# A vision tower on one core: the first layer's experts scatter into two accumulators instead of one

## The chip, the cores and the metric

The kernel runs on one NeuronCore of a Trainium2 chip. The time is device microseconds (us) of one execution of the whole program. Each kernel is executed several times and the median counts.

## What is computed

64 images of 3x96x96 are cut into 36 patches of 16x16 each; with a class token that is 37 tokens per image, 2,368 in all, of width 256. Then come two layers. Each is attention within an image followed by a mixture of experts, with a residual and a layer norm after both:

```python
h = tok(x)                                   # patch embedding, class token, positions
h = layernorm(h + attn0(h))                  # 16 heads, a band of 64 to both sides (wider than 37 tokens)
h = layernorm(h + ffn0(h))                   # shared expert + 8 routed experts, top 2, 512 hidden, silu gate
h = layernorm(h + attn1(h))                  # 8 heads, low-rank q, k and v
h = layernorm(h + ffn1(h))                   # 8 routed experts, top 2, 1024 hidden, gelu
```

In ffn0 each token's result is the shared expert's output plus, for its two best experts, a weight times the expert's output. A residual is added and the sum is normalised by the next stage.

## The kernel before, in words

The program is a row of stages, with a barrier of all engines between them: build_attention0 (0 to 317 us), build_routing for layer 0, build_experts for layer 0 (399 to 763 us), build_attention1 (763 to 1017 us), build_routing and build_experts for layer 1, and build_final_norm. Between stages the tokens lie in DRAM tensors of 2,496 rows (2,368 tokens and 128 dummy rows) by 256 floats: x1, sum0, x3 and sum1. Every matrix product is made of three fp16 products (high and low halves), hence the pairs of tiles called _hl. In the profile the names are shortened: e_ are tiles of the experts, a_ of the attentions, sum is sum0 or sum1, x is x1 or x3 (or the tile x of a stage).

**Routing.** After it has planned which token goes to which slot, the stage copies the stage's input rows into the sum (sum<-x, L692), so that the experts only add to them. That is the residual.

**Experts.** Tokens are handled in tiles of 128 slots: first 19 tiles of the shared expert, then at least 3 tiles for each routed expert, 64 in layer 0, rounded up to an even number. Tile T goes through these steps:
- POOL gathers 128 rows of x1 by an indirect DMA into the single tile x (gather, L1122). It does so four tiles ahead (LAG = 4) in its program, and before each gather it waits until PE has turned the rows of the tile before.
- PE turns x into psX (turn, L1024) in the middle of its work on tile T-1. ACT and DVE copy it to xt_hl as two halves.
- PE multiplies by the first weights (L1043, 48 matmuls of 128x128 in layer 0), ACT and DVE apply silu and the gate, PE multiplies by the second weights (second, L1015, 12 matmuls), one tile later.
- DVE scales the result by the slot's weight into y, which has two buffers (weigh_rows, L1186). It waits until the scatter of tile T-2, which read that buffer, has landed.
- POOL scatters y to the rows of the sum by an indirect DMA that adds in DRAM (scatter, L1131). Two tiles can hold the same token, and an add that overlaps another one on the same row can be lost. So before it issues a scatter, POOL waits until the one before has landed: the wait on the semaphore "scattered" at L1128.

POOL's program is one queue: gather T+4, scatter T, gather T+5, scatter T+1, and so on, with a small copy of row numbers after each (L1115). SP loads the next expert's weights in four pieces as the halves of the last ones have been made (L995), and in the end of layer 0's stage the resident inputs of the second attention.

**Attention.** Both attentions handle pairs of images (32 of them), 74 tokens each, in a software pipeline written out by hand. run_steps calls one step function for each engine; in it, a part with skew k works on pair (step - k). Every engine runs the parts of a step in the order of its program, so a part that waits holds all behind it on that engine. In the second attention:
- SP loads 2 x 37 rows of sum0 into one of four buffers of x (L1355, skew 0), after h2 of the pair four before is done, and stores 2 x 37 rows of the result to x3 (L1360, skew 7). In SP's program the store of a step comes after its load, and it waits for h3.
- DVE takes the statistics of x (L1662, skew 0), POOL raises the variance to -1/2 (L1567), ACT normalises x into h2 (L1509, skew 1). The pairs then go through turning, latents, queries, scores, softmax, mixing, output and a second norm (skews 2 to 7). POOL adds a bias to h2 (L1557), makes the second norm's factor (L1562) and a low half (L1571).

In the first attention's stage SP first loads the weights, sets the dummy rows of x1 to zero (L209), loads the resident inputs of routing (L84), and then, step by step, the patches (L216) and the stores of rows to x1 (L221).

Of the kernel before, what the change touches and what calls it, by code (L numbers as in the profile page):

```python
# [18 lines left out]
D = 256  # L19
# [97 lines left out]
def build_attention0(nc, io, x1, later):  # L117
# [7 lines left out]
    with ExitStack() as ctx:  # L125
# [72 lines left out]
        def _(sp):  # L198
# [10 lines left out]
            sp.dma_start(x1[TOKENS:ROWS, :], io["zero_rows"]).then_inc(S("dummy_out"), 16)  # L209

# [16 lines left out]
            sp.wait_ge(S("later_in"), loaded)  # L227
            sp.wait_ge(S("dummy_out"), 16)
# [680 lines left out]
def build_experts(nc, io, res, x_rows, acc_rows, plan, layer, later=None):  # L909
# [15 lines left out]
    with ExitStack() as ctx:  # L925
# [185 lines left out]
        def _(pool):  # L1111
# [27 lines left out]
            for s in range(2):  # L1139
                gather(s + LAG, s)  # L1140
                scatter(s, s)
# [9 lines left out]
        def _(dve):  # L1151
# [22 lines left out]
            def weigh_rows(T, b):  # L1174
# [8 lines left out]
                if not (isinstance(T, int) and T < 2):  # L1183
                    dve.wait_ge(S("scattered"), (T - 1) * 16)
# [75 lines left out]
def build_attention1(nc, io, res, acc_rows, x3):  # L1260
# [12 lines left out]
    with ExitStack() as ctx:  # L1273
# [22 lines left out]
        x = sb("x", [128, 4, D])  # L1296
# [44 lines left out]
        run = lambda eng, body: run_steps(eng, PAIRS, 7, body)  # L1341
# [3 lines left out]
        def _(sp):  # L1345
# [22 lines left out]
        def _(pe):  # L1368
# [21 lines left out]
            def turn(st):  # L1390
                p, b, _, b4 = st.item(2)
# [7 lines left out]
            def latents(st):  # L1399
                p, b, _, _ = st.item(2)  # L1400
# [7 lines left out]
            def queries(st):  # L1408
                p, b, _, _ = st.item(3)
# [9 lines left out]
            def scores(st):  # L1419
                p, b, _, b4 = st.item(4)  # L1420
# [10 lines left out]
            def transpose_probs(st):  # L1431
                p, b, _, _ = st.item(5)
# [8 lines left out]
            def mix(st):  # L1441
                p, b, _, b4 = st.item(5)
# [12 lines left out]
            def output(st):  # L1455
                p, b, _, _ = st.item(6)
# [5 lines left out]
            def step(st):  # L1462
                if st.active(4):
                    scores(st)
                if st.active(6):
                    output(st)
                if st.active(2):
                    turn(st)
                if st.active(5):
                    transpose_probs(st)  # L1470
                if st.active(3):
                    queries(st)
                if st.active(5):
                    mix(st)
                if st.active(2):
# [5 lines left out]
        def _(act):  # L1481
# [6 lines left out]
            def step(st):  # L1488
                if st.active(6):
                    p, b, _, _ = st.item(6)  # L1490
# [4 lines left out]
                if st.active(3):  # L1495
                    p, b, _, b4 = st.item(3)
# [7 lines left out]
                if st.active(1):  # L1504
                    p, b, _, b4 = st.item(1)
# [3 lines left out]
                    nc.scalar.activation(h2[:, b4], x[:, b4], ACT.Identity, scale=rstd[:, 0:1], bias=shift[:, 0:1]).then_inc(S("h2"), 1)  # L1509
                if st.active(7):  # L1510
                    p, b, hp, _ = st.item(7)
# [3 lines left out]
                if st.active(4):  # L1515
                    p, b, _, _ = st.item(4)
                    act.wait_ge(S("shifted"), p + 1)
                    nc.scalar.activation(prob[:, b], prob[:, b], ACT.Exp, scale=1.0 / (QS * WS * (DK + DR) ** 0.5)).then_inc(S("exp"), 1)
                if st.active(2):
                    p, b, _, b4 = st.item(2)  # L1520
# [3 lines left out]
                if st.active(5):  # L1524
                    p, b, _, _ = st.item(5)
# [4 lines left out]
                if st.active(3):  # L1530
                    p, b, _, _ = st.item(3)
# [4 lines left out]
                if st.active(4):  # L1536
                    p, b, _, _ = st.item(4)
# [7 lines left out]
        def _(pool):  # L1545
# [4 lines left out]
            def step(st):  # L1550
                if st.active(4):
                    p, b, _, b4 = st.item(4)
# [5 lines left out]
                if st.active(6):  # L1558
                    p, b, _, _ = st.item(6)
# [3 lines left out]
                if st.active(0):  # L1563
                    p, b, _, b4 = st.item(0)
# [3 lines left out]
                if st.active(4):  # L1568
                    p, b, _, _ = st.item(4)
# [6 lines left out]
        def _(dve):  # L1576
# [29 lines left out]
            def step(st):  # L1606
                if st.active(6):
                    p, b, _, _ = st.item(6)
# [4 lines left out]
                if st.active(3):  # L1613
                    p, b, _, b4 = st.item(3)
# [4 lines left out]
                if st.active(1):  # L1619
                    p, _, _, _ = st.item(1)  # L1620
# [3 lines left out]
                if st.active(7):  # L1624
                    p, _, _, _ = st.item(7)
# [3 lines left out]
                if st.active(4):  # L1629
                    p, b, _, _ = st.item(4)  # L1630
# [5 lines left out]
                if st.active(6):  # L1636
                    p, b, hp, b4 = st.item(6)
# [4 lines left out]
                if st.active(2):  # L1642
                    p, b, _, b4 = st.item(2)
                    dve.wait_ge(S("ht_high"), p + 1)
                    nc.vector.tensor_tensor(ht_hl[:, b, 1], psX[:], ht_hl[:, b, 0], ALU.subtract).then_inc(S("ht_low"), 1)
                if st.active(6):
# [245 lines left out]
```

## Time and profile before

| | us |
|---|---|
| median of 3 runs | 1386.07 |
| lowest and highest | 1382.38, 1386.48 |
| the profiled execution: time | 1382.75 |
| the profiled execution: span of the trace | 1380.9 |
| busy: PE, DVE, ACT, POOL | 1027.0, 907.0, 729.0, 712.2 |
| mean granted PE clock | 0.801 |

The span goes from the first to the last instruction; the time includes what lies around it. PE is TensorE's matmul queue, PEld its weight loads, DVE the vector engine, ACT the scalar engine, POOL the GpSimd engine, SP the sync engine and SPq its queue of DMA issues. A granted clock of 1.0 is 2.4 GHz and 0.5 is 1.2 GHz. "Idle before <-X" names what ended the wait of an engine as inferred from the semaphores.

### The profile page before, as it was taken

Reading aid. Unit: us, or ns where it says so; the run is one execution under the profiler, and the core shown is the slowest. Engines: PE = TensorE matmul, PEld = TensorE weight load, DVE = VectorE, ACT = ScalarE, POOL = GpSimd, SP = SyncE. Lnnn points to the kernel's source line nnn. Section 1 sums busy time; section 2 is a strip of 40 time slices with the busy share of each in tenths; the row PEclk is TensorE's granted clock in tenths of the full one; section 3 lists DMA queues with packets and bytes.
Section 4 is the critical chain, followed back from the end, with each engine's and each line's share of the span. In section 5 each row is a group of like instructions: output and inputs, shape, how many; then the busy total and the mean of one; then the engine's idle time right before and its main releaser. Section 6 shows DMA issues by size and latency. Waiting matters only on the chain. (4 is left out here: it accounts for less than half of the span.)

```text
span 1380.9 us, 48480 instructions
## 1 busy us (share of the span) xinstructions
PE 1027.0 (74%) x16920; PEld 922.9 (67%) x16920; DVE 907.0 (66%) x2998; ACT 729.0 (53%) x2060; POOL 712.2 (52%) x1098
## 2 busy tenths in 40 slices
PE   3888888864539977888883488888845399999970
PEld 3777777754528877777773377777735298989960
DVE  4888888864945554546552577777839487766643
ACT  3666666652633433434441376666636387766641
POOL 5777777750726655656565233333306145555652
PEclk9999999875569999999997555555555599999995
DMA  3011111105023334335533000000041256343225
GB/s 111 21 37 34 34 34 34 28 14 195 1 84 73 56 88 92 75 70 139 144 55 50 20 18 25 21 22 21 19 159 59 78 169 173 82 110 78 53 47 152
DMA packets 62719, 95.85 MB, mean 69 GB/s; under 512 B 10606, under 2 KB 46928, under 8 KB 61968
## 3 DMA queue, kind: packets, MB, share of 16 engines
q1 hardware_dynamic: 41872, 65.55, 14.9%
q0 software_dynamic: 20736, 28.85, 12.1%
q8 instruction: 66, 1.08, 0.3%
q14 instruction: 45, 0.37, 0.1%
HBM read 73.20 MB, written 26.54 MB: 72 GB/s over the span
## 5 line engine op out<-in xcount | busy, mean ns | idle before, releaser
L1043 PE MATMUL e_psH<-e_xt_hl,e_w_hl 128*128 128x128 f16 x4992 | 321.4, 222 | 4.2 <-DVE e_xt_hl L1193 4.0
L1043 PEld LDWEIGHTS e_psH<-e_xt_hl,e_w_hl 128*128 128x128 f16 x4992 | 303.8, 100 | 10.0 <-issue 4.1
L1131 POOL DMA_INDIRECT sum<-e_y,e_y_rows x106 | 178.4, 1683 | 140.2 <-DVE e_y L1186 94.0
L1015 PE MATMUL e_psY<-e_w_hl,e_hid_hl 128*128 128x256 f16 x1740 | 208.8, 274 | 2.5 <-DVE e_y L1186 1.7
L1122 POOL DMA_INDIRECT e_x<-x,e_idx x114 | 122.3, 1073 | 128.3 <-PE e_psX L1024 64.2
L1015 PEld LDWEIGHTS e_psY<-e_w_hl,e_hid_hl 128*128 128x128 f16 x1740 | 166.8, 98 | 21.3 <-issue 1.9
L1214 DVE TENSOR_TENSOR e_hid_hl<-e_hidden,e_hid_hl 128x256 f16<-128x256 f32 x290 | 122.1, 424 | 21.2 <-ACT e_hid_hl L1084 17.9
L1193 DVE TENSOR_TENSOR e_xt_hl<-e_psX,e_xt_hl 128x256 f16<-128x256 f32 x106 | 45.0, 424 | 135.4 <-ACT e_xt_hl L1071 135.3
L1099 ACT ACTIVATE e_hidden<-e_psH,e_b 128x128 f32<-128x128 f32 x328 | 100.5, 376 | 56.0 <-PE e_psH L1043 54.5
L1071 ACT ACTIVATE e_xt_hl<-e_psX 128x256 f16<-128x256 f32 x106 | 41.2, 388 | 157.5 <-PE e_psH L1043 128.2
L1024 PE MATMUL e_psX<-routing_eye,e_x 128*128 128x128 f32 x212 | 45.8, 299 | 103.5 <-DMA e_x<-x,e_idx 103.4
L1084 ACT ACTIVATE e_hid_hl<-e_hidden 128x256 f16<-128x256 f32 x208 | 86.5, 424 | 25.5 <-PE e_psY L1015 20.7
L1024 PEld LDWEIGHTS e_psX<-routing_eye,e_x 128*128 128x128 f32 x212 | 21.9, 144 | 115.0 <-DMA e_x<-x,e_idx 114.7
L1562 POOL TENSOR_TENSOR a_rstd<-a_var_eps,a_half_power 128x1 f32<-128x1 f32 x32 | 17.6, 551 | 138.7 <-DVE a_var_eps L1666 138.7
L1115 POOL COPY e_y_rows<-plan_rows 128x1 int32 (+1 forms) x108 | 86.9, 805 | 0.0
L774 POOL TENSOR_SCALAR r_in_lane_p<-routing_lane,r_lane_f 128x128 f16<-128x128 f16 x56 | 48.6, 886 | 56.5 <-DVE r_lane_neg L846 56.5
L1093 ACT ACTIVATE e_gate<-e_psH 128x256 f32<-128x256 f32 x126 | 47.7, 378 | 46.1 <-PE e_psH L1043 46.1
L1186 DVE TENSOR_SCALAR e_y<-e_psY,e_slot_w 128x256 f32 (+1 forms) x63 | 30.5, 484 | 61.4 <-DMA sum<-e_y,e_y_rows 56.4
L239 PE MATMUL a_psEQK<-a_x_hl,a_w_emb 128*128 128x72 f16 x1152 | 56.7, 222 | 17.2 <-POOL a_x_hl L470 16.0
L239 PEld LDWEIGHTS a_psEQK<-a_x_hl,a_w_emb 128*128 128x128 f16 x1152 | 53.5, 116 | 17.8 <-issue 17.7
L1171 DVE SCALAR_TENSOR_TENSOR e_w_hl<-plan_w_stage,e_w_hl 128x512 f16<-128x512 f32 (+1 forms) x88 | 64.0, 782 | 0.3 <-ACT e_w_hl L1066 0.3
L1223 DVE TENSOR_TENSOR e_hidden<-e_psH,e_gate 128x256 f32<-128x256 f32 x126 | 53.3, 423 | 12.6 <-ACT e_gate L1093 11.8
(269 smaller groups left out, 2530.6 us busy)
## 6 DMA issues: line engine op xcount, KB each, us to landing
plan_w_stage<-experts SPq DMA_DIRECT2D x56, 256.0 KB
plan_w_stage<-experts SPq DMA_DIRECT2D x32, 384.0 KB
a_x_in<-patches SPq DMA_DIRECT2D x32, 216.0 KB
sum<-x SPq DMA_DIRECT2D x2, 2496.0 KB
x<-a_h SPq DMA_DIRECT2D x128, 37.0 KB
r_x<-x SPq DMA_DIRECT2D x6, 640.0 KB
a_x<-sum SPq DMA_DIRECT2D x64, 37.0 KB
plan_w_stage<-experts SPq DMA_DIRECT2D x1, 2048.0 KB
```

Of the source, the lines that this page charges most:

```text
L239: ins = nc.tensor.matmul(out, left[0](a, c), right[0](b, c), start=first and n == 0, stop=last and n == len(todo) - 1)
L1015: ins = nc.tensor.matmul(psY[:], hid_hl[:, a, m], down_w(b, z, m), start=m == 0 and (a, z) == (0, 0), stop=m == HC - 1 and a == 1)
L1024: ins = nc.tensor.transpose(psX[:, c], x[:, c * 128:(c + 1) * 128], eye[:])
L1043: ins = nc.tensor.matmul(psH[k % NB][:, z, mm], up_w(b, a, z, c, 2 * k + mm), xt_hl[:, r, c], start=i == 0, stop=i == 3 * DC - 1)
L1084: nc.scalar.activation(hid_hl[:, 0, 2 * k:2 * k + 2], hidden[:, 2 * k:2 * k + 2], ACT.Copy).then_inc(S("hid_high_act"), 1)
L1099: ins = nc.scalar.activation(hidden[:, m], psH[k % NB][:, 0, mm], ACT.Gelu, scale=1.0 / WS, bias=b1[:, b, m:m + 1])
L1115: nc.gpsimd.tensor_copy(out, plan.rows[:, bass.ds(T, 1)]).then_inc(S(sem), 1)
L1122: nc.gpsimd.indirect_dma_start(out=x[:], out_offset=None, in_=x_rows, in_offset=bass.IndirectOffsetOnAxis(ap=idx[:, b:b + 1], axis=0)).the ...
L1131: nc.gpsimd.indirect_dma_start(out=acc_rows, out_offset=bass.IndirectOffsetOnAxis(ap=y_rows[:, b:b + 1], axis=0), in_=y[:, b], in_offset=N ...
L1171: nc.vector.scalar_tensor_tensor(w_hl[:, 1 - b, 1, piece(k)], w_stage[:, piece(k)], WS, w_hl[:, 1 - b, 0, piece(k)], ALU.mult, ALU.subtrac ...
L1214: nc.vector.tensor_tensor(hid_hl[:, 1, part], hidden[:, part], hid_hl[:, 0, part], ALU.subtract).then_inc(S("hid_low"), 1)
L1223: nc.vector.tensor_tensor(hidden[:, part], psH[k % NB][:, 1], gate[:, part], ALU.mult).then_inc(S("hid"), 1)
```

## The change

sum0 gets a companion, more0, of the same size, which is set to zero. In layer 0, even tiles scatter into sum0 and odd tiles into more0; each has a semaphore of its own, and the wait for the scatter before stands behind the issue of the next (free_rows), together with an increment of y_free, on which DVE now waits. In layer 1 both names are the same tensor, and the wait stays ahead of the issue. The first attention's SP program zeroes more0 in 20 DMAs. The second attention loads both sums, POOL adds them with a new part of skew 1, and all later parts have their skews raised by two: the statistics from 0 to 2, h2 from 1 to 3, the store from 7 to 9.

```diff
@@ build_attention0, SP
             sp.dma_start(x1[TOKENS:ROWS, :], io["zero_rows"]).then_inc(S("dummy_out"), 16)
+            for r in range(0, ROWS, DUMMY):
+                n = min(DUMMY, ROWS - r)
+                sp.dma_start(second_sum[r:r + n, :], io["zero_rows"][0:n]).then_inc(S("second_sum"), 16)
...
+            sp.wait_ge(S("second_sum"), -(-ROWS // DUMMY) * 16)
@@ build_experts, POOL
-            def scatter(T, b):
+            def free_rows(T, even, b):
 
-                wait_alone(pool, S, "scattered", T * 16)
+                if not (isinstance(T, int) and T == 0):
+                    pool.wait_ge(S(f"scattered{1 - b}"), even * 8 + (16 if b else 0))
+                    pool.sem_inc(S("y_free"), 1)
+
+            def scatter(T, even, b):
+
                 wait_alone(pool, S, "y_rows", T + 1)
                 wait_alone(pool, S, "y", T + 1)
-                nc.gpsimd.indirect_dma_start(out=acc_rows, out_offset=bass.IndirectOffsetOnAxis(ap=y_rows[:, b:b + 1], axis=0), in_=y[:, b],
-                                             in_offset=None, compute_op=ALU.add).then_inc(S("scattered"), 16)
+                if sums[0] is sums[1]:
+                    free_rows(T, even, b)
+                nc.gpsimd.indirect_dma_start(out=sums[b], out_offset=bass.IndirectOffsetOnAxis(ap=y_rows[:, b:b + 1], axis=0), in_=y[:, b],
+                                             in_offset=None, compute_op=ALU.add).then_inc(S(f"scattered{b}"), 16)
+                if sums[0] is not sums[1]:
+                    free_rows(T, even, b)
                 row_numbers(y_rows[:, 1 - b:2 - b], T + 1, "y_rows")
...
             with pool.Fori(2, end, 2) as s:
                 for b in range(2):
                     gather(s + LAG + b, b)
-                    scatter(s + b, b)
-            pool.wait_ge(S("scattered"), end * 16)
+                    scatter(s + b, s, b)
+            for b in range(2):
+                pool.wait_ge(S(f"scattered{b}"), end * 8)
@@ build_experts, DVE
                 if not (isinstance(T, int) and T < 2):
-                    dve.wait_ge(S("scattered"), (T - 1) * 16)
+                    dve.wait_ge(S("y_free"), T - 1)
@@ build_attention1
-        x = sb("x", [128, 4, D])
+        x = sb("x", [128, 4, 2, D])
...
-        run = lambda eng, body: run_steps(eng, PAIRS, 7, body)
+        run = lambda eng, body: run_steps(eng, PAIRS, 9, body)
@@ build_attention1, SP
                     for i in range(2):
-                        sp.dma_start(x[i * SLOT:i * SLOT + SEQ, b4], acc_rows[bass.ds(p * PAIR + i * SEQ, SEQ), :]).then_inc(S(f"x_in{b4}"), 16)
-                if st.active(7):
-                    p, b, hp, _ = st.item(7)
+                        for n in range(2):
+                            sp.dma_start(x[i * SLOT:i * SLOT + SEQ, b4, n], sums[n][bass.ds(p * PAIR + i * SEQ, SEQ), :]).then_inc(S(f"x_in{b4}"), 16)
+                if st.active(9):
+                    p, b, hp, _ = st.item(9)
@@ build_attention1, POOL
+                if st.active(1):
+                    p, b, _, b4 = st.item(1)
+                    pool.wait_ge(S(f"x_in{b4}"), 64 * (st.h + (1 if st.u >= 1 else 0)))
+                    nc.gpsimd.tensor_tensor(x[:, b4, 0], x[:, b4, 0], x[:, b4, 1], ALU.add).then_inc(S("x"), 1)
@@ build_attention1, DVE (and in the same way all parts of all engines)
-                if st.active(0):
-                    p, _, _, b4 = st.item(0)
-                    dve.wait_ge(S(f"x_in{b4}"), 32 * st.h + 32)
-                    nc.vector.bn_stats(stats[:], x[:, b4]).then_inc(S("stats"), 1)
+                if st.active(2):
+                    p, _, _, b4 = st.item(2)
+                    dve.wait_ge(S("x"), p + 1)
+                    nc.vector.bn_stats(stats[:], x[:, b4, 0]).then_inc(S("stats"), 1)
@@ build
-        for layer, x, total in ((0, x1, sum0), (1, x3, sum1)):
+        for layer, x, totals in ((0, x1, [sum0, more0]), (1, x3, [sum1, sum1])):
```

## Rows read from the trace of the kernel before

**Rows 1.** Busy time by stage: us, each engine's busy us, granted clock, DMA share, GB/s

```profile
399.00:763.00 364.00, 287.10 (x3908) 265.92 (x3908) 181.67 (x474) 141.43 (x349) 211.32 (x262) 0.95 0.39 83
763.00:1017.00 254.00, 196.92 (x3760) 169.62 (x3760) 182.56 (x720) 151.73 (x452) 80.53 (x133) 0.54 0.07 21
```

**Rows 2.** Timeline of layer 0's experts: start us, us, instruction, idle before it

```profile
601.10 1.61 POOL L1131 DMA_INDIRECT sum<-e_y,e_y_rows  x1 [1.53 <-DVE e_y L1186]
601.22 0.44 PE L1024 MATMUL e_psX<-routing_eye,e_x 128*128 128x128 f32 x2 [1.29 <-DMA e_x<-x,e_idx]
...
603.07 1.01 POOL L1122 DMA_INDIRECT e_x<-x,e_idx  x1 [0.16 <-issue]
...
605.17 0.48 DVE L1186 TENSOR_SCALAR e_y<-e_psY,e_slot_w 128x256 f32 x1 [0.49 <-DMA sum<-e_y,e_y_rows]
...
605.91 0.44 PE L1024 MATMUL e_psX<-routing_eye,e_x 128*128 128x128 f32 x2 [0.27 <-DMA e_x<-x,e_idx]
606.06 1.61 POOL L1131 DMA_INDIRECT sum<-e_y,e_y_rows  x1 [1.77 <-DVE e_y L1186]
...
610.82 0.44 PE L1024 MATMUL e_psX<-routing_eye,e_x 128*128 128x128 f32 x2 [0.49 <-DMA e_x<-x,e_idx]
```

**Rows 3.** The same timeline while the next expert's weights load

```profile
499.46 2.28 POOL L1131 DMA_INDIRECT sum<-e_y,e_y_rows  x1 [1.60 <-DVE e_y L1186]
...
502.10 1.02 POOL L1122 DMA_INDIRECT e_x<-x,e_idx  x1 [0.16 <-issue]
...
506.92 0.69 PE L1024 MATMUL e_psX<-routing_eye,e_x 128*128 128x128 f32 x2 [3.03 <-DMA e_x<-x,e_idx]
507.68 2.26 POOL L1131 DMA_INDIRECT sum<-e_y,e_y_rows  x1 [4.36 <-DVE e_y L1186]
```

**Rows 4.** Waits of PE from 400 to 757 us: total us, times, longest

```profile
PE e_psX L1024 <- DMA e_x<-x,e_idx: 74.9, 52, 23.7
```

**Rows 5.** Timeline of POOL where a scatter waits for nothing

```profile
651.95 1.01 POOL L1122 DMA_INDIRECT e_x<-x,e_idx  x1 [1.25 <-PE e_psX L1024]
...
653.32 1.61 POOL L1131 DMA_INDIRECT sum<-e_y,e_y_rows  x1 [0.16 <-POOL e_idx L1115]
```

**Rows 6.** Timelines of the program's start and of the copy into the sum

```profile
4.70 0.67 SPq L209 DMA_DIRECT2D x<-zero_rows  x1
...
7.45 0.43 SPq L84 DMA_DIRECT2D routing_eye<-eye_f  x1
...
14.05 1.10 ACT L402 ACTIVATE a_x_hl<-a_x_in 128x432 f16<-128x432 f32 x2 [2.28 <-DMA a_x_in<-patches]
...
330.36 0.59 SPq L692 DMA_DIRECT2D sum<-x  x1
341.12 0.36 SPq L695 DMA_DIRECT2D plan_index<-all_index  x1
```

**Rows 7.** Second attention: SP's issues; DMA rate in slices of 0.25 us, 778 to 788, 896 to 906

```profile
768.80 21.64 SPq L1355 DMA_DIRECT2D a_x<-sum  x16
...
L1360 SPq DMA_DIRECT2D x<-a_h x64: 225/249/330, 806.8 to 1013.0; - x64
...
GB/s 25 20 20 25 20 25 20 25 20 20 25 20 25 20 25 20 25 20 25 20 25 20 20 25 20 25 20 25 20 20 25 20 25 20 25 20 20 25 20 25
DMA packets 224, 0.22 MB, mean 22 GB/s; under 512 B 6, under 2 KB 224, under 8 KB 224
...
GB/s 8 16 25 25 25 25 25 20 25 25 25 25 25 25 25 20 25 25 20 20 25 25 25 25 25 25 20 25 25 25 25 25 25 25 25 20 25 25 25 25
DMA packets 234, 0.23 MB, mean 23 GB/s; under 512 B 6, under 2 KB 234, under 8 KB 234
```

**Rows 8.** Second attention, DVE: its wait for a_x, 797 to 985 us, and its last statistics

```profile
DVE a_stats L1662 <- DMA a_x<-sum: 14.9, 12, 1.4
...
979.64 0.40 DVE L1662 BATCH_NORM_STATS2 a_stats<-a_x 128x6 f32<-128x256 f32 x1
```

**Rows 9.** Waits of POOL in the second attention, 850 to 1000 us

```profile
POOL a_rstd L1562 <- DVE a_var_eps L1666: 97.8, 22, 5.5
```

More of the change, by code:

```diff
@@ L116, in run_steps, with build_attention0 @@
         body(Step(t // unroll, t % unroll, unroll, total))
-def build_attention0(nc, io, x1, later):
+def build_attention0(nc, io, x1, second_sum, later):
     HEADS, HD = 16, 16
@@ L906, in __init__, with build_experts @@
         self.w_stage = ctx.enter_context(nc.sbuf_tensor(f"plan{layer}_w_stage", [128, width], F32))
-def build_experts(nc, io, res, x_rows, acc_rows, plan, layer, later=None):
+def build_experts(nc, io, res, x_rows, sums, plan, layer, later=None):
     gated = layer == 0
@@ L1140, in _ @@
                 gather(s + LAG, s)
-                scatter(s, s)
+                scatter(s, 0, s)
             end = pool.value_load(plan.bounds[0:1, NE + 1:NE + 2], min_val=TE * MIN_TILES, max_val=plan.most) + MIN_TILES
@@ L1257, in attention1_inputs, with build_attention1 @@
     ])
-def build_attention1(nc, io, res, acc_rows, x3):
+def build_attention1(nc, io, res, sums, x3):
     NH, DK, DL, DR = 8, 128, 32, 32
@@ L1390, in turn @@
             def turn(st):
[L1391 removed]
+                p, b, _, b4 = st.item(4)
                 pe.wait_ge(S("h2"), p + 1)
@@ L1462, in step @@
             def step(st):
+                if st.active(6):
+                    scores(st)
+                if st.active(8):
+                    output(st)
                 if st.active(4):
[L1464 to L1467, printed above, removed]
                     turn(st)
+                if st.active(7):
+                    transpose_probs(st)
                 if st.active(5):
-                    transpose_probs(st)
-                if st.active(3):
                     queries(st)
-                if st.active(5):
+                if st.active(7):
                     mix(st)
-                if st.active(2):
+                if st.active(4):
                     latents(st)
@@ L1508, in step @@
                     wait(act, S("h2_bias"), p - 3)
-                    nc.scalar.activation(h2[:, b4], x[:, b4], ACT.Identity, scale=rstd[:, 0:1], bias=shift[:, 0:1]).then_inc(S("h2"), 1)
-                if st.active(7):
-                    p, b, hp, _ = st.item(7)
+                    nc.scalar.activation(h2[:, b4], x[:, b4, 0], ACT.Identity, scale=rstd[:, 0:1], bias=shift[:, 0:1]).then_inc(S("h2"), 1)
+                if st.active(9):
+                    p, b, hp, _ = st.item(9)
                     act.wait_ge(S("shift2"), p + 1)
@@ L1606, in step @@
             def step(st):
-                if st.active(6):
-                    p, b, _, _ = st.item(6)
+                if st.active(8):
+                    p, b, _, _ = st.item(8)
                     for i in range(2):
@@ L1794, in build @@
 def build(nc, io, out):
-    x1, sum0, x3, sum1 = (nc.dram_tensor(n, (ROWS, D), F32).ap() for n in ("x1", "sum0", "x3", "sum1"))
+    x1, sum0, more0, x3, sum1 = (nc.dram_tensor(n, (ROWS, D), F32).ap() for n in ("x1", "sum0", "more0", "x3", "sum1"))
     with ExitStack() as whole:
@@ L1799, in build @@
         attention1 = attention1_inputs(nc, whole, io)
-        build_attention0(nc, io, x1, routing)
-        for layer, x, total in ((0, x1, sum0), (1, x3, sum1)):
+        build_attention0(nc, io, x1, more0, routing)
+        for layer, x, totals in ((0, x1, [sum0, more0]), (1, x3, [sum1, sum1])):
             if layer == 1:
-                build_attention1(nc, io, attention1, sum0, x3)
+                build_attention1(nc, io, attention1, (sum0, more0), x3)
             with ExitStack() as ctx:
                 plan = Plan(nc, ctx, layer, 1 if layer == 0 else 0)
-                build_routing(nc, io, routing, x, total, plan, layer)
-                build_experts(nc, io, routing, x, total, plan, layer, attention1 if layer == 0 else None)
+                build_routing(nc, io, routing, x, totals[0], plan, layer)
+                build_experts(nc, io, routing, x, totals, plan, layer, attention1 if layer == 0 else None)
     build_final_norm(nc, sum1, out)
```

120 lines of the change are left out of this document (60 added, 60 removed).

## The prediction

> **What bounds the kernel now.** I began with busy time, clock and DMA share by stage [rows 1]. The experts of the first layer take 364 us, 26% of the span, with PE busy for 287 us of them at nearly full clock (0.95). The second attention takes 254 us at half clock with no engine above 78%, and its DMA share is 0.07 at 21 GB/s. One of 16 DMA engines is a share of 0.0625, so that number is to be remembered.
>
> Next the timeline of one routed tile of layer 0 [rows 2]. A scatter starts at 601.10 and the next at 606.06: 4.96 us. The profile names DVE's e_y as what releases the scatter, but e_y itself was released by the DMA of the scatter before (at about 605.1), and the scatter waits for the same event (L1128). So a scatter takes about 4.0 us to land, POOL needs 0.9 us more to start the next, and the gather at 603.07 is queued behind the scatter on POOL. PE turns e_x at 605.91 and again at 610.82, 4.91 us apart, having waited 0.49 us for that gather. PE without that wait needs 4.42 us. The chain that sets the pace is scatter, landing, next scatter, gather, turn.
>
> While the weights of the next expert load, the same chain is slower [rows 3]: 499.46 to 507.68 is 8.2 us, and PE stands 3.03 us. I count eight such cycles (two or three at each of the loads near 500, 536, 581 and 670 us), 6.7 to 8.4 us, mean 7.8. In the experts of three or four tiles between 616 and 668 us the cycles are 5 to 6 us and POOL waits for PE, so the scatter isn't the limit there. In all, PE waited 74.9 us for gathers [rows 4], of which 23.7 us is the one wait before the first tile: 51.2 us can be gained at most while tiles run.
>
> **Part 1: two accumulators.** Scatter T no longer waits for scatter T-1 to land; POOL issues it and only then waits (free_rows), before its gather. Two outstanding scatters give 2P = landing + the work that follows the wait (row numbers 0.8, gather and index copy 1.4, plus gaps: some 2.5 us), so P = 3.2 us by the chain. POOL's own work is 1.97 us from scatter to gather [rows 2] and 1.37 us from gather to the next scatter where nothing is awaited [rows 5], plus a semaphore increment, for which I take 0.2 us: 3.5 us. Both are under PE's 4.42 us, which becomes the limit. DVE now waits for POOL's y_free instead of the DMA: it comes about 3.4 us after a turn (0.3 wait, 1.0 gather, 0.4 copy, 1.6 issue, 0.1). In [rows 2] e_y ran 4.0 us after the turn of 601.22 and 0.7 us before the next, without holding PE; at a period of 4.42 it would run 0.9 us before the next. Costed at nothing, covered by that margin; if it is gone, DVE's lateness goes to the next tile's hidden rows and PE waits by as much.
> The sum for the stage: some 40 plain cycles from 4.92 to 4.42, -20 us; eight under weight load from 7.8 to 5.4 (a gather lands there 4.7 us after its issue, as from 502.1 to 506.9, plus 0.4 turn and 0.3 of waits), -19 us; the last three cycles, with PE done, from 4.9 to 3.5, -4 us. Together -43, rounded to **-42 us**. Bounds: -52 (all of PE's waits) and -20 (plain cycles alone, if gathers under load stay as late as now).
> In layer 1 the order of waits is as before, with the increment passed by POOL; POOL has over 2 us of idle per tile there. Nothing, or 1 us at most.
>
> **Part 2: zeroing more0.** 20 DMAs of 128 KB go to SP's queue ahead of the resident inputs and the first patches. The same DMA into x1 held SP for 0.67 us, a plain load 0.43 us, each with a gap of 0.04 [rows 6]: 9.4 to 14.2 us, I take 12. The bytes (2.5 MB) are those of the copy sum<-x, which took at most 10.8 us (330.36 to 341.12), so they move while SP issues, and the patches find the queue nearly empty. ACT waited 2.28 us for the first patches and began right as they landed, so nothing covers the delay: **+12 us** (9 to 15).
>
> **Part 3: the second attention.** Each pair of images has now four loads instead of two, beside two stores, each of 37 rows (37 KiB, 37,888 bytes) [rows 7]. SP issues sixteen loads from 768.80 on, the first store is issued at 806.8. So between 778 and 788 us only loads move, queued far ahead: the rate is a steady 20 to 25 GB/s, 218 packets of 1 KB after the 6 small ones in 10 us, 37 to a load: 1.70 us for each, one after the other. With stores mixed in, 228 packets in 10 us is 1.62 us for each DMA; without the two low slices at its start 1.56, so a store takes about 1.41 us. That is one DMA engine at its limit: loads don't run side by side. The Trainium skill ("DMA: Bandwidth & Descriptors", section "Why a DMA increments its semaphore by 16 and not by 1") has a DMA from SP spread over the largest count up to 16 that divides the slowest dimension; 37 is prime, so it would use one engine. By that rule, the trace agrees (share 0.07).
> Today four DMAs want 6.2 us of a step of 6.4 to 7.8 us, already near the limit: 12 of DVE's steps wait 14.9 us in total for a_x [rows 8]. With six DMAs a step wants 4 x 1.70 + 2 x 1.41 = 9.6 us, above anything the engines need. So this stage becomes DMA-bound: up to the load of pair 31 the one engine serves 128 loads and 44 stores (22 pairs are stored by then): 217.6 + 62.0 = 280 us. Loads began to move at about 770.3 us, 1.5 us after the first issue; POOL's memset of x, twice as long, adds 1.5 us. The last load lands at about 1052.5, POOL's add and waits take 1 us, and stats of pair 31 start at about 1054 instead of 979.64 [rows 8]. The drain after it is as before. **+74 us.** The deeper prefetch, which would take away the 14.9 us, is in that number and gains nothing more. Bounds: every DMA at the highest slice, 25 GB/s (1.52 us): +55; every DMA at 1.70 us and the engine idle 3% of the time: +95.
> The Trainium skill (same page, section "Specifications") gives 27 GiB/s, 29 GB/s, per DMA engine. An estimate by it: 1.31 us for each DMA, 225 us for 172, attention +20 and the whole 10 us faster. The trace disagrees: no saturated slice is over 25 GB/s.
> POOL's new add of 128x256 (0.73 us, as h_bias) lies ahead of a wait of 97.8 us in 22 steps [rows 9], 4.4 us each: nothing. Its cover holds as long as x has landed. Two more skews add nearly empty steps at both ends, within the error of the above. SP issues two more DMAs per step; behind them wait the stores, which nobody needs for two steps.
>
> **Sum.** -42 + 12 + 74 = +44 us. The profiled execution has a span of 1380.9 and a time of 1382.75; the median is 1386.07, and against it the forecast is **1430 us**.
>
> **Rivals.** (a) The one DMA engine doesn't limit the second attention, because loads from two tensors overlap. Then the stage only loses its 14.9 us of waits and pays 4 us of fill: -11, the whole -42 + 12 - 11 = -41, **1345 us**. It decides if a load pair lands in under 3.2 us beside the other pair; against it, sixteen loads that were free to overlap in [rows 7] didn't. 0.09 with everything near it (in-between cases down to -5).
> (b) The gain with the experts is not realised, because scatters and gathers share one software queue and the gather, not the scatter's wait, is late: the plain cycles stay near 4.8 and only 15 us are gained: **1457 us**. For it: the gather lands 0.8 us after the scatter. Against it: it is issued 2 us later than it could be. 0.14.
> (c) The change doesn't do what it says, the two sums' waits being one chain still. The wait is after the issue in layer 0, so this holds only if y_free delays PE: experts 0, **1472 us**, 0.04.
> (d) All terms cancel within 4 us: 0.03.
> The forecast itself: 0.70. The bounds of its terms reach from +12 to +90 if all fall on one side, which I don't expect; its own range is 1405 to 1452; taking in most of (b), **1402 to 1458**. A change within 0.3% is 4 us, about what a measurement of this kernel can tell from none. Faster 0.09, same 0.03, slower 0.88.
>
> **What would show it.** In the profile after: PE's first matmul at about 28 us instead of 15.96. In layer 0 scatters 4.4 us apart, PE's wait for e_x under 15 us, the stage near 322 us. In the second attention steps of 9.6 us, a DMA rate of 23 to 24 GB/s without lulls, POOL waiting for a_x ahead of its add, some 330 us in all. Wrong it would be if steps there stay under 8 us, if the rate exceeds 30 GB/s, or if scatters stay 4.9 us apart.

## The result and the profile after

The changed kernel takes **1424.28 us** (median of 4 runs, 1422.49 to 1424.96), the kernel before 1384.22 us in the same rounds (4 runs, 1381.73 to 1386.48). The ratio is 1.0269, interval 1.0237 to 1.0302: 40 us slower, where 44 us had been forecast.

The profiled execution of after has a time of 1424.96 us and a span of 1423.1. I cut both spans at the same three marks (the first instruction on POOL of the routing of either layer and of the second attention), which gives the length of each stage:

| us | first attention | routing and experts of layer 0 | second attention | rest |
|---|---|---|---|---|
| before | 317.1 | 446.3 | 256.1 | 361.5 |
| after | 323.4 | 398.6 | 336.8 | 364.3 |
| difference | +6.3 | -47.7 | +80.7 | +2.8 |
| forecast | +12 | -42 | +74 | 0 |

**The experts.** Stretches inside the experts of layer 0 and of the second attention in the changed kernel: from:to, length, busy us of PE, PEld, DVE, ACT and POOL, granted clock, DMA share, GB/s. They answer to [rows 1].

```profile
406.00:722.00 316.00, 275.38 (x3908) 260.62 (x3908) 182.97 (x474) 141.35 (x350) 218.26 (x263) 0.96 0.46 96
722.00:1056.00 334.00, 206.43 (x3760) 170.26 (x3760) 195.74 (x720) 147.18 (x452) 102.21 (x165) 0.51 0.07 23
```

The experts take 316 us instead of 364, the second attention 334 instead of 254, at the same DMA share of 0.07 as before. Rows of the timeline of the experts, the same place as [rows 2]:

```profile
590.99 1.80 POOL L1142 DMA_INDIRECT more<-e_y,e_y_rows  x1 [0.62 <-issue]
...
592.16 0.39 PE L1028 MATMUL e_psX<-routing_eye,e_x 128*128 128x128 f32 x2
593.38 1.01 POOL L1126 DMA_INDIRECT e_x<-x,e_idx  x1 [0.40 <-POOL e_y_rows L1119]
594.75 1.61 POOL L1142 DMA_INDIRECT sum<-e_y,e_y_rows  x1 [0.16 <-issue]
595.94 0.48 DVE L1200 TENSOR_SCALAR e_y<-e_psY,e_slot_w 128x256 f32 x1 [0.36 <-DVE e_slot_w L1192]
596.38 0.39 PE L1028 MATMUL e_psX<-routing_eye,e_x 128*128 128x128 f32 x2
597.58 1.01 POOL L1126 DMA_INDIRECT e_x<-x,e_idx  x1 [0.80 <-POOL e_y_rows L1119]
...
598.95 1.61 POOL L1142 DMA_INDIRECT more<-e_y,e_y_rows  x1 [0.16 <-DMA sum<-e_y,e_y_rows]
...
600.59 0.39 PE L1028 MATMUL e_psX<-routing_eye,e_x 128*128 128x128 f32 x2
```

Scatters alternate between "more" and "sum", 3.76 and 4.20 us apart; POOL stands 0.16 to 0.62 us ahead of them, where it stood 1.5 to 1.8 us in [rows 2]. PE turns at 592.16, 596.38 and 600.59, 4.21 us apart, with no wait before a turn: PE sets the pace, as forecast, but its own period is 4.21 us and not 4.42. A stretch of plain tiles has PE busy all of the time:

```profile
450.00:475.00 25.00, 25.00 (x371) 24.11 (x369) 14.72 (x43) 11.06 (x30) 19.35 (x25) 1.00 0.37 60
```

Under the weight load, as in [rows 3], a scatter follows the one before in 5.59 us instead of 8.2, and PE stands 2.19 and 0.66 us instead of 3.03; PE's waits for gathers from 400 to 705 us are the last line:

```profile
500.91 1.61 POOL L1142 DMA_INDIRECT sum<-e_y,e_y_rows  x1 [0.17 <-issue]
503.87 0.44 PE L1028 MATMUL e_psX<-routing_eye,e_x 128*128 128x128 f32 x2 [2.19 <-DMA e_x<-x,e_idx]
506.50 1.61 POOL L1142 DMA_INDIRECT more<-e_y,e_y_rows  x1 [0.16 <-issue]
508.96 0.44 PE L1028 MATMUL e_psX<-routing_eye,e_x 128*128 128x128 f32 x2 [0.66 <-DMA e_x<-x,e_idx]
...
PE e_psX L1028 <- DMA e_x<-x,e_idx: 43.3, 16, 23.6
```

Less the 23.6 us before the first tile, 19.7 us of waits are left of 51.2 [rows 4].

**The start.** SP issues the zeroing for 12.58 us; the patches follow, and ACT waits 14.61 us for them, where it waited 2.28 [rows 6]. PE begins at 28.48 us instead of 15.96.

```profile
5.34 12.58 SPq L212 DMA_DIRECT2D more<-zero_rows  x20
24.14 9.40 SPq L219 DMA_DIRECT2D a_x_in<-patches  x6
26.62 1.13 ACT L406 ACTIVATE a_x_hl<-a_x_in 128x432 f16<-128x432 f32 x2 [14.61 <-DMA a_x_in<-patches]
28.48 2.32 PE L243 MATMUL a_psEQK<-a_x_hl,a_w_emb 128*128 128x72 f16 x36 [28.48 <-POOL a_x_hl L474]
```

**The second attention.** First POOL's waits for x, 32 of them, then three of its adds, then the DMA rate in slices of 0.25 us from 900 to 910 us and its packets, then the last add and the last statistics. They answer to [rows 7] and [rows 8].

```profile
POOL a_x L1569 <- DMA a_x<-more: 202.4, 32, 8.9
...
876.29 0.72 POOL L1569 TENSOR_TENSOR a_x<-a_x 128x256 f32<-128x256 f32 x1 [6.78 <-DMA a_x<-more]
886.05 0.72 POOL L1569 TENSOR_TENSOR a_x<-a_x 128x256 f32<-128x256 f32 x1 [6.77 <-DMA a_x<-more]
895.81 0.72 POOL L1569 TENSOR_TENSOR a_x<-a_x 128x256 f32<-128x256 f32 x1 [6.79 <-DMA a_x<-more]
...
GB/s 25 25 25 20 25 20 25 20 20 25 20 25 20 25 20 25 20 25 20 20 25 25 25 25 20 25 25 25 25 25 25 25 20 25 25 25 25 25 25 25
DMA packets 234, 0.23 MB, mean 23 GB/s; under 512 B 6, under 2 KB 234, under 8 KB 234
...
L1569 POOL TENSOR_TENSOR a_x<-a_x x32: 721/722/760, 737.1 to 1013.0; 128x256 f32<-128x256 f32 x32
1019.40 0.40 DVE L1681 BATCH_NORM_STATS2 a_stats<-a_x 128x6 f32<-128x256 f32 x1
```

A step takes 9.76 us (forecast 9.6), and POOL waits 6.8 us of each for "more". No slice is above 25 GB/s and none is a lull: transfer follows transfer. The 32 adds themselves cost 23 us on POOL and nothing on the path. The last statistics start at 1019.40, 297.4 us after the stage's start at 722.0; before it was 216.3 us (979.64 less the same mark at 763.3). That is the +81.

### The profile page after: what moved, and what is told of

The parts are those of the page before. It is cut to its first block and busy times, and to the rows that moved or that the text cites. A ratio compares the mean times of both kernels' runs of the same rounds, so it can differ in the third digit from the quotient of the medians.

```text
span 1423.1 us, 48630 instructions
## 1 busy us (share of the span) xinstructions
PE 1021.2 (72%) x16920; PEld 914.1 (64%) x16920; DVE 921.3 (65%) x2998; ACT 723.0 (51%) x2060; POOL 740.2 (52%) x1130
## 5 line engine op out<-in xcount | busy, mean ns | idle before, releaser
L1047 PEld LDWEIGHTS e_psH<-e_xt_hl,e_w_hl 128*128 128x128 f16 x4992 | 300.3, 99 | 10.6 <-issue 4.8
L1126 POOL DMA_INDIRECT e_x<-x,e_idx x114 | 125.5, 1101 | 180.6 <-PE e_psX L1028 135.0
L1142 POOL DMA_INDIRECT sum<-e_y,e_y_rows x74 | 121.7, 1644 | 30.1 <-DMA sum<-e_y,e_y_rows 16.3
L1569 POOL TENSOR_TENSOR a_x<-a_x 128x256 f32<-128x256 f32 x32 | 23.2, 724 | 202.4 <-DMA a_x<-more 202.4
L1119 POOL COPY e_y_rows<-plan_rows 128x1 int32 (+1 forms) x108 | 97.8, 906 | 0.0
L1524 ACT ACTIVATE a_h<-a_x,a_shift,a_rstd 128x256 f32<-128x256 f32 x32 | 19.2, 601 | 127.0 <-DVE a_shift L1642 127.0
L243 PE MATMUL a_psEQK<-a_x_hl,a_w_emb 128*128 128x72 f16 x1152 | 50.8, 212 | 30.2 <-POOL a_x_hl L474 28.5
L1097 ACT ACTIVATE e_gate<-e_psH 128x256 f32<-128x256 f32 x126 | 47.7, 378 | 46.1 <-PE e_psH L1047 46.1
L1642 DVE SCALAR_TENSOR_TENSOR a_shift<-a_moments,a_rstd 128x1 f32<-128x1 f32 x32 | 15.6, 486 | 82.4 <-POOL a_rstd L1586 82.3
L243 PEld LDWEIGHTS a_psEQK<-a_x_hl,a_w_emb 128*128 128x128 f16 x1152 | 47.9, 109 | 30.9 <-issue 30.3
```

The lines of the kernel that those rows point to most:

```text
L243: ins = nc.tensor.matmul(out, left[0](a, c), right[0](b, c), start=first and n == 0, stop=last and n == len(todo) - 1)
L1047: ins = nc.tensor.matmul(psH[k % NB][:, z, mm], up_w(b, a, z, c, 2 * k + mm), xt_hl[:, r, c], start=i == 0, stop=i == 3 * DC - 1)
L1119: nc.gpsimd.tensor_copy(out, plan.rows[:, bass.ds(T, 1)]).then_inc(S(sem), 1)
L1126: nc.gpsimd.indirect_dma_start(out=x[:], out_offset=None, in_=x_rows, in_offset=bass.IndirectOffsetOnAxis(ap=idx[:, b:b + 1], axis=0)).the ...
L1142: nc.gpsimd.indirect_dma_start(out=sums[b], out_offset=bass.IndirectOffsetOnAxis(ap=y_rows[:, b:b + 1], axis=0), in_=y[:, b], in_offset=No ...
```

## The experiments

Ten kernels ran in three groups, each group beside the kernel before. Stage lengths below are cut at the same marks as above, each in the one profile of its run.

### One DMA engine, or something else

The first two ask whether the second attention is long because each 37-row transfer goes through one DMA engine. e1_split changes only the shape of the transfers:

```diff
-                            sp.dma_start(x[i * SLOT:i * SLOT + SEQ, b4, n], sums[n][bass.ds(p * PAIR + i * SEQ, SEQ), :]).then_inc(S(f"x_in{b4}"), 16)
+                            for at, rows in ((0, 32), (32, 5)):
+                                sp.dma_start(x[i * SLOT + at:i * SLOT + at + rows, b4, n], sums[n][bass.ds(p * PAIR + i * SEQ + at, rows), :]).then_inc(S(f"x_in{b4}"), 16)
...
-                        sp.dma_start(x3[bass.ds(p * PAIR + i * SEQ, SEQ), :], h3[i * SLOT:i * SLOT + SEQ, b]).then_inc(S(f"h3_out{b}"), 16)
+                        for at, rows in ((0, 32), (32, 5)):
+                            sp.dma_start(x3[bass.ds(p * PAIR + i * SEQ + at, rows), :], h3[i * SLOT + at:i * SLOT + at + rows, b]).then_inc(S(f"h3_out{b}"), 16)
```

> The changed kernel, with each load and store of 37 rows in the second attention cut into one of 32 rows and one of 5. Theory 1 (the 37-row transfers all sit on one DMA engine, which is full): 32 rows spread over 16 engines and 5 over 5, so the first engine gets 3 of 37 rows; POOL's wait for a_x ahead of its add (202 us) all but vanishes, the steps fall from 9.8 us to about 6.4, the stage from 337 us to about 245, the whole from 1424 to about 1332. Rival 1 (the longer pipeline with POOL's add at the head of each step sets 9.8 us): nothing moves, 1424. Rival 2 (SP's issues set it): twelve issues in place of six in a step, at 0.4 to 0.7 us, so 5 to 8.4 us a step, 1332 to 1385, and SP without idle time.

Measured: 1329.96 us (4 runs), ratio to before 0.9616 (0.9568 to 0.9665). The stage takes 243.2 us instead of 336.8. Of e1_split: the attention's stretch, POOL's waits for x, the DMA rate from 850 to 860 us with its packets, and two adds.

```profile
726.00:967.00 241.00, 196.50 (x3760) 168.72 (x3760) 187.28 (x720) 149.26 (x452) 103.53 (x165) 0.55 0.13 32
...
POOL a_x L1571 <- DMA a_x<-more: 10.8, 5, 4.1
...
GB/s 0 127 16 8 70 66 16 0 0 0 0 0 131 12 8 16 115 16 4 0 20 94 33 4 111 41 0 29 103 16 4 111 33 8 0 0 0 0 115 16
DMA packets 513, 0.34 MB, mean 34 GB/s; under 512 B 185, under 2 KB 513, under 8 KB 513
...
856.00 0.73 POOL L1571 TENSOR_TENSOR a_x<-a_x 128x256 f32<-128x256 f32 x1
862.72 0.72 POOL L1571 TENSOR_TENSOR a_x<-a_x 128x256 f32<-128x256 f32 x1
```

The same bytes now come in bursts of up to 131 GB/s with lulls between them, a step takes 6.7 us, and POOL waits for x 10.8 us in all instead of 202.4. There are twice as many DMAs, and it is 94 us faster: the number of bytes, the number of DMAs and the add are not the bound, the way they are spread is. Nor are SP's issues (the second rival): with twelve of them in a step, SP still waits 45.8 us in all for the results that it stores, between 760 and 950 us. The Trainium skill ("DMA: Bandwidth & Descriptors", section "Why a DMA increments its semaphore by 16 and not by 1") has 32 rows go over 16 engines, 5 over five and 37, a prime, over one. By that rule, the trace agrees: a slice of 131 GB/s is five times what one engine moved above. The packets fit too, if each engine's share ends in one of the small ones: in the changed kernel 228 large packets came with 6 small ones, 38 to one, and here 328 with 185, 1.8 to one, where the rule gives 222 to 126, 1.8 to one, for six transfers of each kind. The trace does not number the engines.

e2_one_load keeps the 37-row transfers and the add, but takes half of the loads away. It leaves the odd tiles' results out of the second attention, so it computes something else and serves for its time alone:

```diff
-                        for n in range(2):
+                        for n in range(1):
...
-                    pool.wait_ge(S(f"x_in{b4}"), 64 * (st.h + (1 if st.u >= 1 else 0)))
+                    pool.wait_ge(S(f"x_in{b4}"), 32 * (st.h + (1 if st.u >= 1 else 0)))
```

> The changed kernel without the loads of more0 (POOL adds the zeros that x was cleared to; the odd tiles' results are left out of the second attention). The skews, the add and the waits all stay; only 64 of 192 DMAs of 37 rows are gone. Theory 1: the stage falls from 337 us to about 245 to 250 (a little under the 256 of the kernel before, whose statistics waited 15 us for a_x, which two more steps of prefetch take away), the whole to about 1335. Rival 1 (skews and POOL's add): stays above 1410.

Measured: 1332.67 us, ratio 0.9659 (0.961 to 0.9707), stage 247.4 us. So of all that the change does in this stage, the 64 more loads of one sum cost 89 us, and everything else nothing that can be seen here. The stage is even 9 us under the kernel before, presumably by the deeper prefetch; that reason is argued and not shown.

### What the experts gain, and from what

e3_wait_first keeps both accumulators but waits for the other's landing before the issue, in layer 0 too:

```diff
                 wait_alone(pool, S, "y", T + 1)
-                if sums[0] is sums[1]:
+                if True:
                     free_rows(T, even, b)
...
-                if sums[0] is not sums[1]:
-                    free_rows(T, even, b)
```

> The changed kernel with the wait for the scatter before put back ahead of the issue in layer 0 too; both sums, the zeroing and the double loads stay. My account of the gain (the chain scatter, landing, next scatter): scatters go back to 4.9 us apart, 8 us under weight loads, and the whole is 45 to 48 us slower, about 1471. Rival (the gain comes from something else in the new arrangement, such as DVE waiting on y_free instead of the DMA or two destinations in DRAM): under 20 us slower.

Measured: 1453.42 us, ratio 1.0539 (1.0482 to 1.0596), 29 us slower than the changed kernel: neither my account (45 to 48) nor its rival (under 20). The stage is 431.0 us: 32 us longer than in the changed kernel, but 15 us shorter than before, although scatters are in one chain again. Two scatters of e3_wait_first, DVE's weighing between them, and PE's waits from 400 to 760 us:

```profile
442.59 1.61 POOL L1142 DMA_INDIRECT more<-e_y,e_y_rows  x1 [1.05 <-DMA sum<-e_y,e_y_rows]
...
447.11 0.48 DVE L1198 TENSOR_SCALAR e_y<-e_psY,e_slot_w 128x256 f32 x1 [0.36 <-DVE e_slot_w L1190]
447.20 1.60 POOL L1142 DMA_INDIRECT sum<-e_y,e_y_rows  x1 [1.43 <-DMA more<-e_y,e_y_rows]
...
PE e_psX L1028 <- DMA e_x<-x,e_idx: 58.7, 38, 23.6
```

The chain's period is 4.61 us here, where [rows 2] has 4.96, with the same landing to wait for. These two are single cycles: the mean of all intervals under 5.1 us between scatters of the stage is 4.72 us in e3_wait_first and 4.89 in the kernel before. What differs is that the landing is the last of POOL's three waits and not the first. The kernel before waits for "scattered", then for "y_rows" and "y", each of these with a semaphore increment behind it; all that comes after the landing is on the chain. My theory after this run: the order alone is worth 12 to 18 us, and it should show in the kernel before, with one accumulator. That is e7_before_wait_last, on the kernel before:

```diff
-                wait_alone(pool, S, "scattered", T * 16)
                 wait_alone(pool, S, "y_rows", T + 1)
                 wait_alone(pool, S, "y", T + 1)
+                wait_alone(pool, S, "scattered", T * 16)
```

> The kernel before with the three waits of a scatter in another order: for its row numbers, for e_y, and only then for the landing of the scatter before. The kernel with the wait put back ahead of the issue kept 15 of the 48 us that the expert stage had gained. Theory: the order did it; with the landing awaited first, the other two waits and their increments (0.4 to 0.5 us) stood between the landing and the issue, now only one increment. Scatters 4.6 us apart instead of 4.9, the whole 12 to 18 us faster. Rival (two destinations or y_free did it): within 4 us of the kernel before.

Measured: 1362.66 us, ratio 0.9879 (0.9839 to 0.992): about 20 us from moving one line, a little more than expected. The stage is 424.9 us instead of 446.3. DVE's e_y is released by the same landing, so its start marks it: in e7_before_wait_last the scatter starts 0.63 us after it, in [rows 2] it was 0.89. The last line is PE's waits from 400 to 757 us, 34.8 us beside 74.9 [rows 4]. Here the long wait before the first tile (23.19 us) ends at 397.76, ahead of that window, so 34.8 is to be set against the 51.2.

```profile
442.46 0.48 DVE L1186 TENSOR_SCALAR e_y<-e_psY,e_slot_w 128x256 f32 x1 [0.38 <-DMA sum<-e_y,e_y_rows]
443.09 1.67 POOL L1131 DMA_INDIRECT sum<-e_y,e_y_rows  x1 [1.35 <-DMA sum<-e_y,e_y_rows]
...
PE e_psX L1024 <- DMA e_x<-x,e_idx: 34.8, 35, 3.9
```

The 0.26 us of that cycle does not make the whole 21 us. From the first scatter to the last there are 63 intervals, 338.9 us in the kernel before and 317.2 in e7_before_wait_last. The eight under weight load fell from 62.3 to 51.9 us, 1.3 us each, and the other 55 by 11 us, 0.2 us each. Why the eight gain so much more was not tried apart; what the timelines show is that POOL's issue of the scatter takes 2.26 to 2.28 us in seven of them in the kernel before [rows 3], and 1.61 to 1.67 us in all eight in e7_before_wait_last.

So of the 47.7 us that the change gained in this stage, 15 to 21 come from the order of waits, which needs no second accumulator, and 26 to 32 from letting two scatters overlap.

### What the zeroing costs

e4_zero_later moves the 20 DMAs of the zeroing from the start to behind the stores of four steps of the first attention, five a step:

```diff
-            for r in range(0, ROWS, DUMMY):
-                n = min(DUMMY, ROWS - r)
-                sp.dma_start(second_sum[r:r + n, :], io["zero_rows"][0:n]).then_inc(S("second_sum"), 16)
...
+                if isinstance(st.h, int) and st.h == 1:
+                    for r in range(5 * st.u * DUMMY, min(5 * (st.u + 1) * DUMMY, ROWS), DUMMY):
+                        n = min(DUMMY, ROWS - r)
+                        sp.dma_start(second_sum[r:r + n, :], io["zero_rows"][0:n]).then_inc(S("second_sum"), 16)
```

> The changed kernel with the 20 zeroing DMAs issued behind the stores of steps 4 to 7 of the first attention, five a step, instead of ahead of the first patches. The first matmul returns from 28.5 to about 16 us. If the delay of 12.5 us at the start is a plain loss: 12 us faster, 1412. If the 6.3 us by which the first attention ended later is all that it costs (the rest made good by steps that ran shorter for their own reasons): 6 us faster, 1418. If the copies only move their cost to the patches or stores of those steps: no change, 1424.

Measured: 1412.29 us, ratio 1.0237 (1.0193 to 1.028), 12 us under the changed kernel's time. The two ratios' intervals overlap (1.0237 to 1.0302 for the changed kernel), but each of the six times, 1408.87 to 1420.80, lies under all ten of the changed kernel (1421.81 to 1427.85, e8_changed_again among them). PE begins at 15.85 us, as before the change, and no cost of the later zeroing shows. A piece of it, and PE's first matmul, in e4_zero_later:

```profile
15.85 2.32 PE L244 MATMUL a_psEQK<-a_x_hl,a_w_emb 128*128 128x72 f16 x36 [15.85 <-POOL a_x_hl L475]
...
16.16 3.06 SPq L226 DMA_DIRECT2D more<-zero_rows  x5
```

One pair of profiles can mislead here. The first attention ends at 323.4, 323.6, 326.8, 327.2 and 327.0 us in the five profiles with the zeroing first (mean 325.6) and at 317.1, 315.8, 313.4, 313.3, 313.3, 312.6 and 311.0 us in the seven without (mean 313.8). The difference is 12 us; before and after alone would have given 6.

### The parts together, and the kernel before with them

e5_split_zero_later is the changed kernel with the edits of e1_split and e4_zero_later. e6_before_split is the kernel before with the split of 32 and 5 rows in its second attention. e8_changed_again is the changed kernel once more, as their common measure.

> The changed kernel with both edits: the 37-row transfers of the second attention cut into 32 and 5 rows, and the zeroing behind the stores of steps 4 to 7. If the two costs are independent: 1330 less 8 to 12 us, 1320, 4.5% faster than the kernel before. If the zeroing's cost returns elsewhere: 1330.

> The kernel before with only the 37-row transfers of the second attention cut into 32 and 5 rows. Theory 1 (the one DMA engine is near its limit in the kernel before too): DVE's 15 us of waits for a_x vanish, the stage falls from 256 to about 241 us, the whole is 13 to 15 us faster. Rival (those waits are the latency of a load issued too late, not a queue on one engine): nothing.

> The changed kernel unaltered, on the chip of the runs beside it, as the base for differences between kernels: 2.7% slower than the kernel before, the first attention ending 6 to 12 us later than before in its profile.

| kernel | us | ratio to before | second attention |
|---|---|---|---|
| e5_split_zero_later | 1322.02 | 0.9562 (0.9521 to 0.9602) | 242.7 |
| e6_before_split | 1361.24 | 0.9856 (0.9813 to 0.9899) | 236.5 |
| e8_changed_again | 1423.94 | 1.0313 (1.0274 to 1.0353) | 337.1 |

The edits nearly add up (102 us beside 94 and 12 alone): with both the changed kernel beats the kernel before by over 4%. And e6_before_split shows that the unsplit transfers cost the kernel before 20 us too, where 13 to 15 had been expected. Among DVE's waits from 797 to 985 us, its wait for a_x, 14.9 us in [rows 8], is gone; these are the largest that are left:

```profile
DVE a_k_hl L1618 <- ACT a_v_hl L1505: 12.2, 28, 0.7
DVE a_r L1643 <- ACT a_h L1516: 11.2, 26, 0.5
DVE a_r L1643 <- PE a_psO L1374: 1.8, 2, 1.5
```

Whether the second accumulator is still worth its price, once both kernels have what it doesn't need, is asked by the last group. e9_one_sum_both is the kernel before with the split and with the wait on "scattered" last; e10_two_sums_again is e5_split_zero_later again, beside it on the same chip.

> The kernel before, one sum, with both edits that helped it alone: the 37-row transfers in 32 and 5 rows and the landing of the scatter before awaited last. They act in different stages; if they add up, 20 and 19 us: about 1343. It is the fair rival of the two sums: what is left to them is then 1343 less 1322, 20 us. If two sums give their whole 33 us here as well, less 12 for the zeroing hidden and what the doubled loads cost, the difference is 20 to 25 us.

> The changed kernel with split transfers and later zeroing once more, on the same chip as the run beside it: 4.4% faster than the kernel before, 1322.

Measured: 1341.95 us (ratio 0.9706, 0.9676 to 0.9735) and 1315.4 us (0.953, 0.9495 to 0.9565). The intervals don't meet; two sums are 26.5 us faster, a little more than the 20 to 25 expected. First the two stretches, experts of layer 0 and second attention, of e9_one_sum_both:

```profile
396.00:738.60 342.60, 286.10 (x3908) 266.44 (x3906) 182.65 (x474) 141.36 (x349) 208.60 (x262) 0.94 0.42 88
738.60:975.60 237.00, 198.37 (x3760) 170.74 (x3760) 180.96 (x720) 151.94 (x452) 80.51 (x133) 0.54 0.09 23
```

and the same two of e10_two_sums_again:

```profile
396.00:706.70 310.70, 272.19 (x3908) 257.53 (x3906) 182.90 (x474) 141.27 (x349) 215.98 (x262) 0.97 0.47 98
706.70:949.60 242.90, 198.85 (x3760) 171.15 (x3760) 187.15 (x720) 149.99 (x452) 103.19 (x165) 0.53 0.13 32
```

The second sum gains 32 us with the experts and costs 6 us in the second attention. That difference is the 26 us. So the double loads and the add are not quite free even when they are spread.

## Why the prediction was right, point by point

**The sign and the sum: right.** +44 was forecast and +40 measured, with the gain, the loss and the start each in its place. The experts' term was off by 6 us one way and the second attention's by 7 the other way. These errors nearly cancelled, so the sum was nearer than its parts, and that was luck. The start's term shows as 6.3 us in this pair of profiles and as 12 over all twelve.

**Second attention, +74 forecast, +81 measured: mechanism right, size a little low.** "One DMA engine at its limit", serving six DMAs in 9.6 us, came out as 9.76 us a step. By the forecast's own count the engine should move for 280 us and POOL's last add follow a microsecond later; from 729.8 us (1.5 us after the first issue at 728.25) to the last add at 1013.0 it took 283. The cost of a DMA was worked out a little low: leaving out the two low slices of [rows 7], 222 large packets moved in 9.5 us, 1.58 us for each DMA and not 1.56. A store is then 1.46 us and a step of six 9.7, nearer to the 9.76 measured. The other way, the sum 770.3 + 1.5 + 280 is 1051.8 and not 1052.5. The rest is in the step "POOL's add and waits take 1 us, and stats of pair 31 start", with two more skews "within the error of the above". The statistics now stand two skews later in DVE's program, behind that step's other work, and start 6.4 us after the add (1013.0 to 1019.40). Two skews of a step nearly 10 us long were not small change.

**The first rival, transfers from two tensors that overlap: refuted** by after itself (no slice over 25 GB/s), by e1_split (94 us back with the same bytes) and by e2_one_load (89 us of stage with half of the loads).

**Experts, -42 forecast, -48 measured: the limit was right, three sizes were not.** First, "PE without that wait needs 4.42 us" was read as one period less one listed wait; PE's own period is 4.21 us, as the changed kernel shows with PE busy 25.00 us of 25. These are the 24 matmuls ahead of a turn, first of the kernel before, where the turn starts at 610.82 [rows 2], then of the changed kernel, where it starts at 600.59:

```profile
608.83 1.50 PE L1043 MATMUL e_psH<-e_xt_hl,e_w_hl 128*128 128x128 f16 x24
...
599.25 1.50 PE L1047 MATMUL e_psH<-e_xt_hl,e_w_hl 128*128 128x128 f16 x24
```

Both are listed with 1.50 us, but where nothing is awaited the turn follows their start in 1.34 us. Before it followed in 1.99: PE stood 0.65 us, and the profile lists 0.49 of it, as it counts the wait from the listed end. Another 0.04 us is in the turn itself (0.27 to the next instruction, 0.23 after the change). For 40 plain tiles the 0.2 us are 8 us more. Second, the eight cycles under weight load gave 14 us (62.3 to 48.1) and not the 19 of "from 7.8 to 5.4"; the other 55 intervals between scatters gave 35 us where 24 had been forecast. Third, "POOL needs 0.9 us more to start the next" took that time as fixed. It was partly the order of three waits; e7_before_wait_last takes part of it away and 21 us off the stage, without overlapping anything. The forecast's -42 was attributed to overlap alone, and by e3_wait_first and e7_before_wait_last a third or more of the gain isn't that (15 to 21 of 48 us). The number survived because both mechanisms end at the same limit, PE.

**The second rival, scatters and gathers held by their common queue: refuted.** Scatters at plain tiles are 4.2 us apart and PE doesn't wait there. Under weight load gathers still come late: 19.7 us of PE's waits remain, where "under 15 us" was forecast, among them the 2.19 and 0.66 us shown above.

**The third rival, that two sums still form one chain: refuted,** and e3_wait_first shows what it would have looked like. At 431.0 us it would have been 32 us slower than after, and not as slow as forecast for that rival, since the order of waits would have given 15 us all the same.

**The start, +12 forecast: right.** SP was held 12.58 us, PE began 12.52 us later, and e4_zero_later gave 12 us back. Nothing covered it at the start, as forecast; in steps 4 to 7 it is covered.

**Layer 1, nothing or 1 us: the rest of the program is 2.8 us longer** in the profile of after, and between 353.9 and 366.6 us in all twelve profiles; nothing can be read from that.

**What stays open.** Why e3_wait_first, with two sums in one chain, has a stage 6 us longer than e7_before_wait_last with one (431.0 and 424.9) wasn't tried apart; its free_rows passes another increment on POOL's path, but that is only argued. That the 37-row transfers share one and the same DMA engine, and are not merely taken from SP's queue one at a time with one engine each, rests on the rule cited above; splitting them cures both, so no run here tells the two apart. The 37-row stores of the first attention were not split.

## What to carry to other kernels

Before a DMA is added to a stage, read what the stage's DMAs do side by side: a flat rate of 20 to 25 GB/s with no lull was one DMA engine's worth here, at a share of 0.07, and the 64 loads added there cost 89 us. Cut such transfers into parts that spread (here 37 rows into 32 and 5) before anything else is tuned. When an engine has several waits ahead of the instruction that a chain hangs on, put the one that comes last in time last in the program, so that nothing is left to do after it. And when a change that reorders waits and also adds a resource is faster, run the reordering alone: here it was a third or more of the gain in its stage, for nothing.

## What the runs showed that I had not expected

**A split of small transfers pays even where the stage isn't bound by them on average:** 20 us in the kernel before, of which [rows 8] showed only 14.9 as waits of DVE. Where the other 5 lay was not looked into.

**SP is held when the transfers queue up on one DMA engine.** In the second attention of the changed kernel each issue occupies SP as long as one transfer takes, where an issue at the program's start took 0.43 us [rows 6]:

```profile
731.36 1.73 SPq L1370 DMA_DIRECT2D a_x<-more  x1
733.13 1.39 SPq L1370 DMA_DIRECT2D a_x<-sum  x1
734.56 1.75 SPq L1370 DMA_DIRECT2D a_x<-more  x1
736.35 1.75 SPq L1370 DMA_DIRECT2D a_x<-sum  x1
```

The mean pitch of these four is 1.66 us, beside 1.70 for a load's transfer [rows 7]; the first four issues of the stage took 0.25 to 0.32 us. In e1_split, where the transfers are spread, a load's issue around 850 us takes 0.34 to 0.41 us. In the changed kernel it cost nothing that shows, since the transfers were the bound; work that stood behind these issues on SP for another engine would have been late.
